# One Trainium2 core, an expert layer: the order of the second half-step in the loop over pairs of table blocks

## The edit

In `step` of ACT, the copy out of the second block moves from ahead of the second half's weight splits to behind them and behind the gate, and `h_high` of block j + 2 moves ahead of `first_out`. In `step` of PE, `go_up` of block j + 3 moves ahead of the pair's second `go_down_far`, and `turn_h` of block j + 2 moves ahead of `merge`. DVE, POOL and SP are as before, and no instruction is added or removed.

```diff
@@ ACT, step
                 x_high(j + 4, (v + 4) % ROWS)
-
-                second_out(j + 1, (v + 1) % ROWS, j * 16 + 16 * (2 - ROWS))
                 w2_high(n + E + 2, (v + 2) % RING, j)
                 w13_high(n + E + 4, (v + 4) % RING, i * 64 + 16 * (E // RING + 1 + (v + 4) // RING), j + 2)
                 gate_of(j + 3, (v + 3) % ROWS)
+
+                second_out(j + 1, (v + 1) % ROWS, j * 16 + 16 * (2 - ROWS))
+                h_high(j + 2, (v + 2) % ROWS)
                 first_out(i * (FAR_ROWS // 2) + v // 2, v % ROWS)
-                h_high(j + 2, (v + 2) % ROWS)
@@ PE, step
                 turn_x(j + 4, (v + 4) % ROWS, i * 32 + 16 * (STATIC // ROWS + 1 + (v + 4) // ROWS))
+                go_up(j + 3, (v + 3) % ROWS, n + E + 3, (v + 3) % RING)
                 go_down_far(j + 1, n + 1, (v + 1) % ROWS, (v + 1) % RING)
-                go_up(j + 3, (v + 3) % ROWS, n + E + 3, (v + 3) % RING)
+                turn_h(j + 2, (v + 2) % ROWS)
                 merge(j, v, i * (FAR_ROWS // 2) + v // 2)
-                turn_h(j + 2, (v + 2) % ROWS)
```

## What the kernel has to compute

```python
scores = softmax(xf @ Wg);  weights, indices = top_k(scores, 4)
for e in range(32):
    tok, w = tokens and weights of the pairs routed to e
    out = (silu(xf[tok] @ W1[e]) * (xf[tok] @ W3[e])) @ W2[e] * w[:, None]
    y = y.at[tok].add(out)
```

## The kernel as it stood

| what | us |
|---|---|
| median of 3 runs (lowest, highest) | 1623.21 (1621.58, 1625.29) |
| profiled execution, its own time | 1624.14 |
| span of the profiled execution, first to last instruction | 1622.3 |
| from the first pair's `merge` to the seventh's | 84.55 (1523.42 to 1607.97) |
| from the seventh pair's `merge` to the end of the span | 14.33 |

### Its profile

How to read it: one execution, slowest core, us unless ns; L and a number is a source line. 1 busy time by engine, 2 the same in 40 slices (tenths; PEclk the granted TensorE clock), 3 DMA queues, 4 the chain that set the end, 5 groups by cost and what they waited for, 6 DMA issues and landing times. The chain is left out here.

```text
span 1622.3 us, 25885 instructions
## 1 busy us (share of the span) xinstructions
PE 1475.7 (91%) x7290; PEld 1197.3 (74%) x7290; DVE 1100.0 (68%) x1723; ACT 917.6 (57%) x1590; POOL 466.5 (29%) x402
## 2 busy tenths in 40 slices
PE   4799999999999999589999999999589999999875
PEld 3677777778778777468788778888468788887664
DVE  5778888888888878266626636645367777776776
ACT  5677767777777766137226235244146666666664
POOL 0111111111111112200040041220536666666444
PEclk9899999999999999889999999999889999999998
DMA  7667666776667765241112012024159999999886
GB/s 242 236 229 229 225 224 228 227 230 232 227 224 230 232 222 192 98 153 40 40 52 71 32 39 65 26 58 172 49 169 259 273 265 267 267 267 252 261 263 201
DMA packets 102773, 294.94 MB, mean 182 GB/s; under 512 B 18498, under 2 KB 36931, under 8 KB 95554
## 3 DMA queue, kind: packets, MB, share of 16 engines
q1 hardware_dynamic: 82722, 256.24, 47.1%
q0 software_dynamic: 20000, 38.10, 11.1%
HBM read 255.94 MB, written 34.41 MB: 179 GB/s over the span
## 5 line engine op out<-in xcount | busy, mean ns | idle before, releaser
L507 DVE TENSOR_TENSOR xa_ctx_lo<-xa_raw,xa_ctx_hi 128x1024 fp32r<-128x1024 f32 x256 | 338.5, 1348 | 61.3 <-ACT xa_ctx_hi L359 60.1
L359 ACT ACTIVATE xa_ctx_hi<-xa_raw 128x1024 fp32r<-128x1024 f32 x256 | 266.1, 1060 | 142.6 <-DMA xa_raw<-ctx_cols 66.4
L2103 DVE TENSOR_TENSOR ex_w_lo<-w_raw,ex_w_hi 128x1024 fp32r<-128x1024 f32 (+1 forms) x96 | 169.8, 1774 | 74.5 <-ACT ex_w_hi L1988 73.6
L1933 POOL DMA_INDIRECT out<-ex_y,shared_near_pair x64 | 132.3, 2067 | 114.6 <-DMA out<-ex_y,shared_near_pair 57.7
L1988 ACT ACTIVATE ex_w_hi<-w_raw 128x1024 fp32r<-128x1024 f32 (+1 forms) x96 | 142.0, 1496 | 24.1 <-PEq L820 24.1
L82 PE MATMUL ex_up<-ex_w_hi,ex_xT_hi 128*128 128x512 f32 x320 | 134.1, 419 | 13.5 <-DVE ex_w_lo L2103 10.5
L309 POOL TENSOR_TENSOR xa_var_eps<-xa_mean_var,xa_eps_pow 128x1 f32<-128x1 f32 x16 | 3.0, 190 | 471.5 <-DVE xa_mean_var L526 471.5
L84 PE MATMUL ex_up<-ex_w_hi,ex_xT_lo 128*128 128x512 f32 x320 | 127.2, 397 | 0.0
L83 PE MATMUL ex_up<-ex_w_lo,ex_xT_hi 128*128 128x512 f32 x320 | 126.2, 394 | 0.0
L82 PE MATMUL xa_scores<-xa_ctx_hi,xa_cw_hi 128*128 128x512 f32 x256 | 102.9, 402 | 7.3 <-DVE xa_cw_lo L507 7.3
L82 PE MATMUL xa_summed<-xa_ctx_hi,xa_probsT_hi 128*128 128x512 f32 x256 | 107.1, 418 | 0.3
(11 more groups left out here) (317 smaller groups left out, 3813.6 us busy)
## 6 DMA issues: line engine op xcount, KB each, us to landing
w_raw<-W_expert SPq DMA_DIRECT2D x50, 1536.0 KB, 9.6
xa_raw<-ctx_cols SPq DMA_DIRECT2D x128, 512.0 KB, 4.6
xa_raw<-ctx_rows SPq DMA_DIRECT2D x128, 512.0 KB, 4.5
out<-sa_acc SPq DMA_DIRECT2D x18, 256.0 KB, 2.0
xa_x_in<-x SPq DMA_DIRECT2D x16, 256.0 KB, 5.5
xa_raw<-W_lT SPq DMA_DIRECT2D x8, 512.0 KB, 4.6
x_rows<-xa_x SPq DMA_DIRECT2D x16, 256.0 KB, 5.0
normed_rows<-sa_xn_second SPq DMA_DIRECT2D x16, 256.0 KB, 2.0
```

Of the source, the lines that this page charges most:

```text
L359: return nc.scalar.activation(out, src, ACT.Copy)
L507: return V.tensor_tensor(out, raw, hi.bitcast(F32), ALU.subtract)
L1933: pool.indirect_dma_start(out, bass.IndirectOffsetOnAxis(ap=pairs, axis=0), y[:, u, :], None, compute_op=ALU.add).then_inc(added, 16)
L2103: return V.tensor_tensor(out, raw, hi.bitcast(F32), ALU.subtract)
```

## A guess before measuring

No engine full; a 14.09 us circle of waits through PE, ACT and DVE bounds each table pair. Six shorter periods (7.9) plus the first pair (1.66) take 9.5 from 1624.14: 1614.6, as a median 1613.7; range 1610.5 to 1619.0.

## Measured

The edit saved 0.69% of the run time.

The kernel after takes 1614.87 us in the median of five runs (1612.81 to 1617.85), the kernel before 1625.29 in five runs beside it (1621.58 to 1632.83). The ratio is 0.9931, with a 95% interval of 0.991 to 0.9952. In two later sets it was 0.9943 (0.9921 to 0.9965) and 0.9946 (0.992 to 0.9973). My forecast of 1613.7 over the 1623.21 known then is 0.9941: all three intervals hold it. The profiled execution of after took 1612.81, with a span of 1611.0.

A forecast was written before the change was run, and what follows sets the result against it.

The forecast's parts named there:

- The old circle: Table-pair loop before: low h, down product, second copy, weights' high and low parts, back to low h; 14.09 us a pair.
- The new circle: Loop after: large low part, up product, second down product, second copy, merge, first copy, rows, weights; 12.78 us a pair.
- the link for which no row stood: Second copy's start to the merge on PE: copy 0.60 us plus an assumed release of 0.20, together 0.80.
- The first pair: First pair of the loop: merge at 1521.76 against 1523.42, 1.66 us gained, with PE at full clock.
- The rival of a clock that falls: PE's clock still falls at the first pair, losing 1.3 us of its gain: 1615; counted inside the forecast's 0.63.
- The sum: Whole span: 7.9 us over six periods plus 1.66 at the first pair, 9.5 us less, with the end unchanged.
- Adds: POOL's adds wait for earlier landings and become the bound: 1616 to 1618; adds or loads taking part of the gain, 0.22.
- The loop of adds: POOL's two adds, landing and next issue: 14.96 us at a landing of 11.8, or 12.66 at the median 9.5.
- Loads: Weight loads in the loop fit with little to spare; rival with all landing after 12 us loses 9 us: 1623.
- the lead of 10.5 us: Estimated time from a weight load's issue until it is needed in the loop; loads land after 6.1 to 10.2.
- the sign of ACT waiting for loads: Sign of a wrong forecast: ACT's high parts begin late because a load has not landed.
- The price that I had set on late loads: Each us a load takes over 10.5 us costs up to one us a pair in the loop.

The follow-up runs named there:

- PE's half: Kernel before with only PE's step in the new order, ACT's step as before: 1639.74 us, ratio 1.0105 to the kernel before.
- the second version: Kernel after with next pair's row transposes ahead of merge, high parts of those rows and next small weights ahead of first copy: 1612.30 us, again 1611.43.
- ACT's half: Kernel before with only ACT's step in the new order, PE's step as before: 1636.07 us, ratio 1.0062 to the kernel before.

## Review

### Why the prediction was right

**The old circle.** Its five links named the one that the change takes away. The half changes bear this out: PE's half, counted with links of the same rows at 15.6 us, took 15.80 at full clock, and either engine's new order alone makes the loop slower.

**The new circle.** Forecast 12.78 us, measured 12.70. From the merge at 1520.75 its links are 1.14 to the first copy, 1.00 to the weights, 2.89 to the large low part (1525.78), 2.43 to the up product, 2.85 to the second down product, 1.65 to the second copy and 0.74 to the merge at 1533.45. Three of them differ from the forecast: 1.14 and not 1.07, 1.65 and not 1.76, and the link for which no row stood, 0.74 and not 0.80. The 0.27 us put between first copy and rows lengthen the period by 0.25, and the 0.50 taken from that place shorten it by 0.51 (12.70 to 12.19): this shows by experiment that the way from first copy to weights lies on the circle. That second copy and merge lie on it rests on their waits, which stand in every period.

**The first pair.** From the low part of its weights to the merge: 9.49 us before (1513.93 to 1523.42), 7.67 after (1513.08 to 1520.75), 1.82 less; I had 1.66. The clock stays at 1.00 where it had fallen, behind a wait of 1.20 and not 2.60 us. The rival of a clock that falls did not come true, in this profile or in the two other ones of the kernel after.

**The sum.** Forecast 9.5 us of the span; measured 1622.3 - 1611.0 = 11.3. The loop's own part is 1.82 + 6 x 1.39 = 10.2. Of the rest 0.28 is the end (14.33 to 14.05) and 0.8 lies ahead of the loop, where nothing was changed and where executions of one kernel differ by more: the first merge of the kernel after is at 1520.75, 1522.03 and 1521.17 in its three profiles, and the medians of the three timings gain 8.2 to 10.4. How near the total came to the forecast is thus in part chance; the distance of the merges is what tests the mechanism.

**The transfers.** Adds: in the three profiles of the kernel after two to four of the seven first adds are ended by a landing, but the last add never, and the merges keep their 12.70 or 12.71 in the mean. The loop of adds is about 12 us by now (1.93 between the two adds, 9.3 for the landing, 0.86) and just fits. The rival stands one step away, as the second version shows. Loads: the lead of 10.5 us and the landings of 8.1 to 10.1 fit too. But the 10.5 are where DVE would be held up; ACT is free for the weights of the second half 9.0 us after their load went out (1532.32 to 1541.35), so the sign of ACT waiting for loads, which I had put down as one of a wrong forecast, shows without costing a period anything. The price that I had set on late loads, one us a pair for each us, was too low: 16.9 us a pair in the mean and not 15 to 15.5 in the run with later loads, where PE's waits ahead of the merge grow to 2.6 to 5.8 us and the clock falls.

### What to carry to other kernels

When no engine is full and a loop still has a fixed period, follow the waits until they close, and add up the links; then do the same for the order after the change, since the next circle sets the gain, not the wait that is removed. Where two engines wait for each other, change both orders together: one alone made this kernel slower, by 1% (PE's) and by 0.6% (ACT's). And before expecting a shorter period to arrive at the end, count what the transfers need in it: here the engines could have had 11.6 us, and with late loads and adds they did not keep it throughout.

### What was not expected of the hardware

The granted clock of PE falls behind waits of one length in some periods and not in others of the same run. With PE's half alone PE waited 3.54 us in each of six periods, and five of them had a clock of 0.90, one of 1.00. With ACT's half alone it waited 2.70 to 2.73 us, and three of six had 0.90. A period with a fall was 0.7 to 0.9 us longer in the first run and 1.6 in the second. In the kernel before the clock fell once in this loop, behind the one wait of 2.60 us; its other waits, up to 2.0 us, and all waits of the kernel after in this loop were followed by 1.00. Nor does the fall have to come when the wait ends. In a period of ACT's half at 0.90 the products behind the wait go on as at full clock for 1 us and only then last 0.60 to 0.63 us, as those of the first pair before, whose stretch stood at 0.50:

```profile
1550.85 0.47 PE L82 MATMUL ex_down<-ex_w_hi,ex_hT_hi 128*128 128x512 f32 x1 [2.73 <-DVE ex_hT_lo L2103]
...
1551.85 0.60 PE L83 MATMUL ex_down<-ex_w_lo,ex_hT_hi 128*128 128x512 f32 x1
1552.26 0.63 PE L84 MATMUL ex_down<-ex_w_hi,ex_hT_lo 128*128 128x512 f32 x1
```
